# Inverse square roots of a first LayerNorm: part on ScalarE, with one Newton iteration instead of three

## The edit

Per batch, ScalarE takes the square root of variance plus epsilon (scaled) in one small activation, placed after five tiles of the batch before. VectorE then has six steps: half of the variance, the reciprocal of ScalarE's root, three steps of one Newton iteration, and minus mean times root. They stand after the tiles 0 (one), 2 (two), 3 (two) and 4 (one). ScalarE's first table is that of the square root; a Gelu activation on a scratch column comes after the last gathered batch. The second LayerNorm, in the main loop, keeps its own steps.

```diff
-LN_STEPS = SQRT_STEPS + 1
+LN_STEPS = 6
+LN_STEPS_AFTER = {0: (0,), 2: (1, 2), 3: (3, 4), 4: (5,)}
+ROOT_AFTER = 5
...
-                if s < SQRT_STEPS:
-                    inverse_sqrt(v, lambda *_: None, rstd_k, moments[:, 1::2], ln_half[:, :], ln_work[:, :],
-                                 ln_scale_step, 0, FSCALE, steps=(s,))
+                half, work = ln_half[:, :], ln_work[:, :]
+                if s == 0:
+                    ins = v.tensor_scalar(half, moments[:, 1::2], EPS, -0.5 / FSCALE ** 2, ALU.add, ALU.mult)
+                elif s == 1:
+                    lone_wait(root_ready, b + 1)
+                    ins = v.reciprocal(rstd_k, ln_root[:, :])
+                elif s == 2:
+                    ins = v.tensor_tensor(work, rstd_k, rstd_k, ALU.mult)
+                elif s == 3:
+                    ins = v.tensor_tensor(work, work, half, ALU.mult)
+                elif s == 4:
+                    ins = v.scalar_tensor_tensor(rstd_k, work, 1.5, rstd_k, ALU.add, ALU.mult)
                 else:
-                    v.scalar_tensor_tensor(nmr_k, moments[:, 0::2], -1.0, rstd_k, ALU.mult, ALU.mult).then_inc(
-                        ln_scale_step, 1)
+                    ins = v.scalar_tensor_tensor(nmr_k, moments[:, 0::2], -1.0, rstd_k, ALU.mult, ALU.mult)
+                ins.then_inc(ln_scale_step, 1)
...
-                        for s in (2 * t, 2 * t + 1):
-                            if s < LN_STEPS:
-                                scale_step(b - 1, (k - 1) % LN_BUFFERS, s)
+                        for s in LN_STEPS_AFTER.get(t, ()):
+                            scale_step(b - 1, (k - 1) % LN_BUFFERS, s)
...
-                        raw_scales(r - 1, range(2 * t, min(2 * t + 2, LN_STEPS)) if t < RAW_TILES - 1
-                                   else range(2 * t, LN_STEPS))
+                        raw_scales(r - 1, LN_STEPS_AFTER.get(t, ()))
...
+            def root(b, k):
+
+                act.wait_ge(moments_ready, b + 1)
+                act.activation(ln_root[:, :], ln_mv[:, 2 * k * LN_TILES + 1:2 * (k + 1) * LN_TILES:2], ACT.Sqrt,
+                               bias=eps_col[:, 0:1], scale=1.0 / FSCALE ** 2).then_inc(root_ready, 1)
...
+                    if t == ROOT_AFTER and not (isinstance(b, int) and b == LN_BATCHES - 1):
+                        root(b + 1, (k + 1) % LN_BUFFERS)
...
-            act.activation(scratch_act[:, :], ones_col[:, :], ACT.Gelu)
+            act.activation(scratch_act[:, :], ones_col[:, :], ACT.Sqrt)
+            root(0, 0)
...
+            root(LN_BATCHES, LN_BATCHES % LN_BUFFERS)
...
+                    if t == ROOT_AFTER and r < RAW_BATCHES - 1:
+                        root(b + 1, (b + 1) % LN_BUFFERS)
...
+            act.activation(scratch_act[:, :], ones_col[:, :], ACT.Gelu)
             act.wait_ge(ready, 1)
```

More of the change, by code:

```diff
@@ L65 @@
 FAR = 1 << 20
-SETUP_STEPS = 21
+SETUP_STEPS = 22
 NEWTON = 3
 SQRT_STEPS = 3 + 3 * NEWTON
-LN_STEPS = SQRT_STEPS + 1
+LN_STEPS = 6
+LN_STEPS_AFTER = {0: (0,), 2: (1, 2), 3: (3, 4), 4: (5,)}
+ROOT_AFTER = 5
 ROUTE_STEPS, FRONT_STEPS = 9, 3 + SQRT_STEPS
@@ L120, in build @@
         ln_mv, ln_rstd, ln_nmr = (sbuf(n, 2 * LN_BUFFERS * LN_TILES) for n in ("ln_mv", "ln_rstd", "ln_nmr"))
-        ln_half, ln_work = sbuf("ln_half", LN_TILES), sbuf("ln_work", LN_TILES)
+        ln_half, ln_work, ln_root = (sbuf(n, LN_TILES) for n in ("ln_half", "ln_work", "ln_root"))
+        eps_col = sbuf("eps_col", 1)
         logit = sbuf("logit", 2 * EXPERTS)
@@ L164, in build @@
             "ln_vector_step", "ln_moments_ready", "ln_scale_step"))
+        root_ready = sem("ln_root_ready")
         consts, iotas = sem("small_inputs_loaded"), sem("iotas_ready")
@@ L431, in _ @@
             own(v.memset(ones_col[:, :], 1.0))
+            own(v.memset(eps_col[:, :], EPS / FSCALE ** 2))
             own(v.memset(dst_f[:, GROUPS * CHUNKS:], float(FAR)))
@@ L484, in raw_scales @@
                 b = LN_BATCHES + r
-                if steps.start == 0:
+                if 0 in steps:
                     lone_wait(feat_ready, featured(b - LN_BUFFERS + 1))
@@ L1043, in ln_batch @@
                                ln_x[k].rearrange("p (t d) -> p t d", d=D), ACT.Copy).then_inc(hi_ready, 1)
-            act.wait_ge(set_up, 2)
-            act.activation(scratch_act[:, :], ones_col[:, :], ACT.Gelu)
+            act.wait_ge(set_up, 3)
+            act.activation(scratch_act[:, :], ones_col[:, :], ACT.Sqrt)
+            root(0, 0)
             over_batches(act, ln_batch)
```

## What the kernel has to compute

```python
x = x + relu((segment_sum(f[src], dst) + f) @ weight1)     # f = layernorm(x)
t = layernorm(x)
x = x + moe(t)      # t + sum over the top 2 experts e of weight_e * (gelu(t @ w1[e] + b1[e]) @ w2[e] + b2[e])
# layernorm(x) = (x - mean) / sqrt(var + 1e-5)
```

## Where the time went without the edit

| what | value |
|---|---|
| median of 3 runs | 2102.17 us |
| the profiled execution's own time | 2101.42 us |
| its span in the profile | 2099.6 us |
| busy: TensorE, VectorE, GpSimd, ScalarE | 1848.0, 1592.2, 1508.1, 759.9 us |
| ScalarE, first 175 us: one tile's features (L1026, L1064) | 587 ns, 588 ns |
| ScalarE: high halves of a batch (L1042), of a gathered batch (L1067), of a weight part (L1074) | 1696, 1483, 1040 ns |
| ScalarE's one table load in the first 175 us | 1283 ns |
| statistics of the gathered batches begin, main loop's first sums on TensorE | 109.08 us, 191.23 us |

### Profiler output for the unedited kernel

How to read it: one execution, slowest core, us unless ns; L and a number is a source line. 1 busy time by engine, 2 the same in 40 slices (tenths; PEclk the granted TensorE clock), 3 DMA queues, 4 the chain that set the end, 5 groups by cost and what they waited for, 6 DMA issues and landing times.

```text
span 2099.6 us, 54768 instructions
## 1 busy us (share of the span) xinstructions
PE 1848.0 (88%) x13356; PEld 1566.5 (75%) x13357; DVE 1592.2 (76%) x4413; ACT 759.9 (36%) x1576; POOL 1508.1 (72%) x1577
## 2 busy tenths in 40 slices
PE   0034999999999999999999999999999999899899
PEld 0003888888888888888878878778878788778778
DVE  8887787877877777777777777777767767667666
ACT  5755333333333333333333333333333333333234
POOL 7357777777777777777777777777777777777750
PEclk9986999999999999999999999999999999999999
DMA  7855455555544554544444444444444444444430
GB/s 288 313 156 152 141 152 143 145 142 142 145 140 140 145 145 141 141 140 143 142 140 137 138 140 135 135 140 135 137 136 136 139 130 135 135 132 130 135 107 16
DMA packets 211691, 302.81 MB, mean 144 GB/s; under 512 B 90040, under 2 KB 157648, under 8 KB 211664
## 3 DMA queue, kind: packets, MB, share of 16 engines
q0 software_dynamic: 75264, 205.62, 34.0%
q1 hardware_dynamic: 116288, 66.48, 11.2%
q10 hardware_dynamic: 20112, 30.41, 4.2%
HBM read 263.31 MB, written 39.06 MB: 144 GB/s over the span
## 4 chain that ended last, share of the span: by engine, by line
POOL 41%; PE 35%; issue 15%; DVE 4%; DMA 2%; ACT 1%; POOLq 1%; DVEq 0%; SPq 0%; ACTq 0%
POOL arena L401 37%; PE sums L856 9%; PE ps_h_even L888 6%; PE ps_y_odd L904 5%; PE ps_h_odd L888 5%; PE ps_y_even L904 5%; POOL raw L401 4%; PE ps_t L930 2%; DMA arena<-in_x 1%; DVE stats L464 1%; PE ps_t L940 1%; DVE stats L497 1%; ACT arena L1064 1%; DVE arena L517 0%; DMA feature_table<-arena 0%
## 5 line engine op out<-in xcount | busy, mean ns | idle before, releaser
L401 POOL DMA_INDIRECT arena<-feature_table,idx x1372 | 1310.7, 955 | 460.3 <-issue 409.8
L856 PE MATMUL sums<-arena,onehot 128*128 128x512 f16 x1708 | 443.3, 389 | 111.3 <-issue 39.5
L586 DVE SCALAR_TENSOR_TENSOR onehot<-node_wide,tile_base,dst_f 128x512 f32 x491 | 359.2, 748 | 104.3 <-issue 62.0
L856 PEld LDWEIGHTS sums<-arena,onehot 128*128 x1708 | 157.7, 99 | 268.4 <-issue 153.6
L1089 ACT ACTIVATE ps_h_even<-ps_h_even,b_sb 128x256 f32<-128x256 f32 x400 | 162.2, 444 | 532.0 <-PE ps_h_even L888 532.0
L1089 ACT ACTIVATE ps_h_odd<-ps_h_odd,b_sb 128x256 f32<-128x256 f32 x400 | 161.9, 444 | 518.4 <-PE ps_h_odd L888 518.4
L695 DVE TENSOR_TENSOR hid_lo<-ps_h_odd,hid_hi 128x512 fp32r<-128x512 f32 x200 | 138.1, 691 | 116.9 <-ACT hid_hi L1094 115.0
L695 DVE TENSOR_TENSOR hid_lo<-ps_h_even,hid_hi 128x512 fp32r<-128x512 f32 x200 | 137.6, 688 | 103.1 <-ACT hid_hi L1094 101.4
L888 PE MATMUL ps_h_even<-tok_hi,w_hi 128*128 128x256 f32 x800 | 194.4, 325 | 6.6 <-issue 5.1
L888 PE MATMUL ps_h_odd<-tok_hi,w_hi 128*128 128x256 f32 x800 | 190.3, 319 | 1.1 <-issue 1.1
L711 DVE SCALAR_TENSOR_TENSOR base_acc<-ps_y_even,comb,base_acc 128x256 f32<-128x256 f32 x402 | 174.6, 476 | 10.9 <-DVE comb_parts L689 10.8
(11 more groups left out here) (142 smaller groups left out, 3615.3 us busy)
## 6 DMA issues: line engine op xcount, KB each, us to landing
arena<-feature_table,idx POOLq DMA_INDIRECT x1372
out<-acc_out ACTq DMA_DIRECT2D x51, 256.0 KB
arena<-in_x SPq DMA_DIRECT2D x14, 896.0 KB, 7.3
feature_table<-arena ACTq DMA_DIRECT2D x14, 896.0 KB, 7.4
edge_sums<-staged SPq DMA_DIRECT2D x98, 128.0 KB
self_rows<-feature_table SPq DMA_DIRECT2D x49, 256.0 KB
agg<-edge_sums SPq DMA_DIRECT2D x49, 256.0 KB
x<-in_x SPq DMA_DIRECT2D x49, 256.0 KB
```

The lines of the kernel that those rows point to most:

```text
L401: pool.indirect_dma_start(into, None, table, bass.IndirectOffsetOnAxis(ap=idx[:, c:c + 1], axis=0)).then_inc(row_in[u], 16)
L586: v.scalar_tensor_tensor(onehot[:, bass.ds(at, CHUNKS * P)].rearrange("p (c n) -> p c n", n=P), node_wide[:, 0:P].unsqueeze(1).to_broadcas ...
L856: mm = pe.matmul(sums[:, bass.ds(b, 2 * D)], onehot[:, bass.ds(a + j * P, P)], row, start=(first and j == 0), stop=False, skip_group_check ...
```

## Timing with the edit

The edit hardly moved the run time (-0.2%).

The changed kernel takes 2097.3 us, the median of 20 runs (2093.2 to 2100.53), beside 2101.47 us for the kernel before (20 runs, 2099.95 to 2103.55). The ratio is 0.998, with a 95% interval of 0.9974 to 0.9987: faster by about 4 us, where some 14 us were forecast (2088 us), and just above the range of 2079 to 2097 us. The traced executions took 2101.42 us before and 2098.65 us after, the second 1.4 us above its median, so the traces show 2.8 us of the gain.

What follows compares the result with a forecast made beforehand. VectorE was taken to set the pace up to about 190 us, then TensorE and GpSimd. Gains of 8.5 us (gathered rows) and 6 us (main LayerNorm), 14.5 us together, gave 2088 us, range 2079 to 2097 us.

Steps and rivals of the forecast that it cites:

- since TensorE and GpSimd both wait for this start, all of it should reach the end: Main loop's start: both engines wait for it, so the whole 14.5 us gained before it should shorten the kernel.
- the 8.5 us of the gathered-row stage: Gathered-row stage: 1.0 us per batch, some 1.4 us in the last, about 8.5 us for eight batches.
- the period falls by about half of that: Main LayerNorm stage: with an iteration 1 us shorter the load ends last, so the period falls by about half.
- 6 us in all from the main LayerNorm stage: Main LayerNorm stage: 7 us from its iterations, less 1 us for transfers that now overlap more.
- some eleven iterations that the first loads do not hold: Main LayerNorm stage: eight iterations at 0.5 us and three, after the early gathers have ended, at 1.0 us.
- their 7.3 us: Loads of x in the main LayerNorm stage: each takes 7.3 us to land after it is issued.
- a full 1 us: Last three counted iterations of the main LayerNorm stage, after the early gathers have ended: 1.0 us gained in each.
- A step costs 0.15 us in line and seven fewer give 1.0 us per batch: VectorE, gathered-row stage: 0.15 us per step between statistics, so seven steps fewer save 1.0 us per batch.
- The reciprocal met no wait for ScalarE's root: Roots are asked for after five features, well ahead of VectorE's reciprocal, so no new wait was expected there.
- The strongest way to a slower kernel: ScalarE: Identity and Sqrt share no table, two loads per batch, some 2117 us; chance of over 0.2% slower 0.05.

## Review

### Why the prediction was wrong

**The main cause.** The end of this kernel is set by GpSimd's gathers from the feature table, which start when the table is stored and then follow each other every 1.25 us without a stop. From the first of them to the end of the span it is 1979.0 to 1981.2 us in all six kernels that were traced: before, changed, the change in either of its two stages alone, and both kernels with lighter loads of x. So what counts is how early the table is ready, and the change made that 3.6 us earlier (119.29 to 115.65 us). The stream itself grew by 0.9 us, and the two traced executions differ by 2.8 us; the gain measured over 20 runs is 4.2 us.

**The step that failed: "since TensorE and GpSimd both wait for this start, all of it should reach the end".** GpSimd does not wait for the start of the main loop, and it is not so either that its gathers by edge begin only there, as the description of the kernel before has it. They begin at 119.29 us, during the gathered-row stage and 71.9 us before TensorE's main loop, and the longest wait for TensorE was 0.3 us, in the kernel before as in the changed one. So the 8.5 us of the gathered-row stage were counted on a path that does not set the end. With VectorE's six new steps in that stage alone the main loop started 8.7 us earlier (182.57 instead of 191.23 us) and the kernel took 2101.74 us, beside 2101.15 us for the kernel before; with the six steps in the main LayerNorm stage alone it took 2095.35 us. In the full change the loop starts 11.4 us earlier, and TensorE's waits for gathered rows grow from 24.2 to 35.9 us.

The profile before showed it. GpSimd's gathers had 410 us of idle time put down to "issue", in pieces of 0.30 us, one after each gather of 0.95 us. GpSimd is therefore only 72% busy and TensorE 88%, which points to TensorE at first sight, while the chain that ended last already gave GpSimd the larger share, 41% to 35%. The Trainium skill (Perfetto Trace Analysis, "Identifying the Most-Contended Engine") takes the busy share of GpSimd as a fair measure of how close it is to its limit. Here the measurement decides otherwise: at 72% it is the engine that sets the end, for 0.30 of every 1.25 us are not counted as busy.

**The second step that failed: "the period falls by about half of that", 6 us in all from the main LayerNorm stage.** The first table gather moved by 3.6 us. VectorE's part did shrink by the full amount, from 4.42 to 3.35 us for seven statistics with their steps, 1.07 us per iteration. The prediction took it that an iteration 1 us shorter has a period about half of that shorter, or 1 us in the last three, and summed this over some eleven iterations that the first loads do not hold. But the period did not fall at all. These are VectorE's aggregations of the fourth and of the fourteenth batch, ten iterations apart, before and then after (timeline):

```profile
26.78 0.58 DVE L480 BATCH_NORM_AGGREGATE ln_mv<-stats 128x2 f32<-128x6 f32 x7
...
98.73 0.58 DVE L480 BATCH_NORM_AGGREGATE ln_mv<-stats 128x2 f32<-128x6 f32 x7
```

```profile
23.94 0.57 DVE L493 BATCH_NORM_AGGREGATE ln_mv<-stats 128x2 f32<-128x6 f32 x7
...
95.87 0.58 DVE L493 BATCH_NORM_AGGREGATE ln_mv<-stats 128x2 f32<-128x6 f32 x7
```

The ten iterations take 71.95 us before and 71.93 us after. The 10.7 us that VectorE saves in them went into waits, most of it into waits for x, which grew from 3.8 to 13.8 us (before, then after, up to 106 us; us in total, times, longest us):

```profile
DVE stats L464 <- DMA arena<-in_x: 3.8, 8, 1.1
```

```profile
DVE stats L478 <- DMA arena<-in_x: 13.8, 9, 3.3
```

The 3.6 us came mostly from places that the sum had put at nothing: 2.8 us from the first three iterations, two of which it had left out as held by the first loads (from the first to the fourth aggregation 16.70 us before, 13.88 us after), and 0.8 us from the end of the stage, after the last aggregation (10.35 and 9.57 us to the first statistics of the gathered rows). That more than half of the 6 us was gained is luck: the gain did not come from where it was forecast. The loads also did not keep their 7.3 us: they took 7.9 us in the median.

The windows show the transfers in four stretches of the main stage, before and then after (columns: stretch, length, busy time of TensorE, its weight loads, VectorE, ScalarE and GpSimd with their counts, granted clock, DMA share, GB/s).

```profile
22.00:44.00 22.00, 0.00 (x0) 0.00 (x0) 20.16 (x85) 16.86 (x28) 17.73 (x15) 1.00 0.91 333
44.00:66.00 22.00, 0.00 (x0) 0.00 (x0) 19.78 (x84) 15.24 (x25) 17.73 (x15) 1.00 0.89 327
66.00:81.00 15.00, 0.00 (x0) 0.00 (x0) 13.28 (x58) 11.10 (x19) 8.59 (x8) 1.00 0.90 328
81.00:95.00 14.00, 0.00 (x0) 0.00 (x0) 13.16 (x58) 10.63 (x17) 0.00 (x0) 1.00 0.82 267
```

```profile
22.00:44.00 22.00, 0.00 (x0) 0.00 (x0) 17.72 (x68) 18.16 (x29) 17.30 (x16) 1.00 0.98 357
44.00:66.00 22.00, 0.00 (x0) 0.00 (x0) 16.36 (x61) 16.14 (x27) 17.35 (x15) 1.00 0.90 339
66.00:81.00 15.00, 0.00 (x0) 0.00 (x0) 12.41 (x49) 11.50 (x20) 6.09 (x5) 1.00 0.82 295
81.00:95.00 14.00, 0.00 (x0) 0.00 (x0) 10.51 (x42) 10.38 (x18) 0.00 (x0) 1.00 0.99 317
```

The DMA share rises from 0.91 to 0.98 in the first stretch, at 357 GB/s, and from 0.82 to 0.99 in the last, where the prediction had given each iteration a full 1 us because the early gathers are over. In the two between it goes from 0.89 to 0.90 and from 0.90 to 0.82, so the engines' throughput may not be all of it. A load is also not issued before the low half of the batch four earlier is done; how far the late issue and how far the slower transfer make x late was not measured singly. With 3.9 MB of loads taken out of this stage in both kernels, the same ten iterations took 66.48 us without the change and 61.51 us with it; the change then moved the first gather by 7.4 us and the time by 6.1 us (2094.21 to 2088.11 us), and the kernel before alone won 6.9 us (2101.15 to 2094.21 us). That shows that the transfers hold this stage.

**What was right.** A step costs 0.15 us in line and seven fewer give 1.0 us per batch: the gathered batch fell from 8.50 to 7.46 us. The reciprocal met no wait for ScalarE's root. The strongest way to a slower kernel, table loads in every batch, did not come. The groups of the changed kernel up to 190 us (line, engine, operation, count | busy us, mean ns | idle before):

```profile
L1036 ACT ACTIVATE ln_root<-ln_mv,eps_col 128x7 f32<-128x7 f32 x22 | 6.3, 286 | 13.6 <-DVE ln_mv L493 8.5 <-issue 5.1
...
L461 DVE RECIPROCAL ln_rstd<-ln_root 128x7 f32<-128x7 f32 x22 | 4.1, 185 | 0.5 <-DVE ln_half L458 0.3
...
L1067 ACT ACT_TABLE_LOAD x1 | 1.3, 1283 | 0.7 <-PEq L1170 0.7
L1100 ACT ACT_TABLE_LOAD x1 | 1.3, 1283 | 0.0
```

There are two table loads in all, one at the start, which the kernel before has too, and one for Gelu after the last gathered batch. The Trainium skill (ScalarE: Activation LUTs, "Table sets: the hidden batching unit") says that cheap functions stand in every set as filler; the trace agrees, as Identity and Copy run between the roots without a load. The root takes 286 ns on ScalarE, the reciprocal 185 ns on VectorE.

### What to carry to other kernels

Before a gain in a starting stage is carried to the end, ask of each engine of the main loop when its own stream begins and whether it ever waits for that stage. An engine whose idle time is only a short fixed gap after every instruction can be the one that sets the end, as GpSimd was here with a busy share of 72%. Test it with the time from that stream's first instruction to the end, which should stay the same when everything else moves. And where compute already waits for loads, shorter compute may turn wholly into longer waits: here 10.7 us of it did, at a DMA share of 0.82 to 0.91 before the change.

### What the runs showed of the hardware that was not expected

A table gather on GpSimd that starts while VectorE's subtraction for the low halves of a gathered batch runs (float16 out, two inputs in SBUF) is held up by it. Before, then after (timeline):

```profile
132.51 1.73 DVE L510 TENSOR_TENSOR raw<-arena,raw 128x1536 f16<-128x1536 f32 x1
133.03 2.02 POOL L401 DMA_INDIRECT arena<-feature_table,idx  x1 [0.30 <-issue]
```

```profile
126.50 1.73 DVE L522 TENSOR_TENSOR raw<-arena,raw 128x1536 f16<-128x1536 f32 x1
...
126.89 2.15 POOL L405 DMA_INDIRECT arena<-feature_table,idx  x1 [0.30 <-issue]
```

The gather normally takes 0.95 us. Each of these two ends 0.81 us after the subtraction's end (132.51 + 1.73 = 134.24 and 133.03 + 2.02 = 135.05 us; 128.23 and 129.04 us), as if it stood still until then. A gather that had begun before the subtraction keeps its 0.95 us (one that starts at 131.78 us in the kernel before). The hold happens once in each of the eight gathered batches, and the eight gathers take 8.9 us over their normal time before and 10.0 us with the change. That fits the stream being 0.9 us longer from first to last gather (1913.53 against 1912.60 us), which takes back part of the 3.6 us; no run tried it by itself. The Trainium skill (SBUF — State Buffer, "SBUF: two separate sides") says that VectorE and GpSimd share a port pair as an exclusive lock, which whichever starts first holds for its whole instruction; a VectorE operation with two inputs in SBUF takes it too, against a GpSimd operation that reads SBUF. The trace agrees: the gather that began first is not lengthened, and one that begins during the subtraction ends 0.81 us after it.
